# Latent projections and the attention that reads them, joined into one program with a shared instruction order

**Trace summary.** How to read it: one execution, slowest core, us unless ns; L and a number is a source line. 1 busy time by engine, 2 the same in 40 slices (tenths; PEclk the granted TensorE clock), 3 DMA queues, 4 the chain that set the end, 5 groups by cost and what they waited for, 6 DMA issues and landing times. The chain is left out here.

```text
span 964.5 us, 18568 instructions
## 1 busy us (share of the span) xinstructions
PE 799.2 (83%) x6443; PEld 466.3 (48%) x6443; DVE 692.0 (72%) x1066; ACT 572.5 (59%) x1222; POOL 269.9 (28%) x371
## 2 busy tenths in 40 slices
PE   6999775589999999999975779999937688777774
PEld 6788553012222222222224569999935566534443
DVE  4588555989999999999604723253229899888894
ACT  1433222079999999999970345554413465568894
POOL 8333242000000000000000045565324445544440
PEclk9999978579999999999995789999975699986797
DMA  6000003101000100132227622222135000000011
GB/s 195 1 0 0 1 33 131 33 18 33 26 21 24 38 22 22 29 81 78 71 81 231 208 65 77 72 67 78 56 122 143 1 1 0 1 1 9 14 34 34
DMA packets 40047, 51.91 MB, mean 54 GB/s; under 512 B 8456, under 2 KB 31240, under 8 KB 39840
## 3 DMA queue, kind: packets, MB, share of 16 engines
q1 hardware_dynamic: 36224, 40.65, 14.1%
q0 software_dynamic: 3744, 10.23, 3.5%
HBM read 36.90 MB, written 13.77 MB: 53 GB/s over the span
## 5 line engine op out<-in xcount | busy, mean ns | idle before, releaser
L867 DVE TENSOR_REDUCE att_mh<-att_ps_m 128x2 f32<-128x1024 f32 x256 | 295.0, 1220 | 14.8 <-PE att_ps_m L795 14.6
L921 ACT ACTIVATE att_e<-att_ps_s 128x512 f32<-128x512 f32 x512 | 277.1, 596 | 19.9 <-PE att_ps_s L814 11.7
L830 PE MATMUL att_ps_o<-att_e,attn_v 128*32 128x256 f32 x2048 | 164.1, 393 | 6.6 <-ACT att_o L909 6.6
L795 PE MATMUL att_ps_m<-attn_k,attn_q 48*128 48x512 bf16 x512 | 104.7, 406 | 20.9 <-DVE att_mh L867 11.7
L814 PE MATMUL att_ps_s<-attn_q,attn_k 51*128 51x512 bf16 x512 | 101.5, 393 | 9.3 <-ACT att_e L921 8.0
L830 PEld LDWEIGHTS att_ps_o<-att_e,attn_v 128*32 128x32 f32 x2048 | 41.2, 108 | 111.5 <-issue 54.9
L878 POOL CAST att_mp<-att_mf 128x16 bf16<-128x16 f32 x16 | 3.1, 196 | 289.0 <-DVE att_mf L860 289.0
L814 PEld LDWEIGHTS att_ps_s<-attn_q,attn_k 51*128 51x128 bf16 x512 | 25.0, 93 | 117.8 <-ACT att_e L921 110.2
L1275 PE MATMUL moe_banks<-moe_mla 128*128 128x128 f32 x624 | 77.2, 278 | 1.6 <-ACT moe_num L1336 1.5
L1477 DVE TENSOR_TENSOR moe_num<-moe_banks,rw_b 128x256 f32<-128x256 f32 x39 | 16.6, 425 | 84.3 <-PE moe_banks L1285 81.6
L1275 PEld LDWEIGHTS moe_banks<-moe_mla 128*128 128x128 f32 x624 | 73.8, 194 | 2.3 <-issue 1.7
(11 more groups left out here) (264 smaller groups left out, 1390.5 us busy)
## 6 DMA issues: line engine op xcount, KB each, us to landing
rw_w<-w_dram SPq DMA_DIRECT2D x8, 512.0 KB, 4.8
moe_w<-w_dram SPq DMA_DIRECT2D x8, 512.0 KB
rw_w<-moe_results SPq DMA_DIRECT2D x8, 512.0 KB, 9.1
qk_parts<-qkv_part SPq DMA_DIRECT2D x16, 192.0 KB, 2.3
X<-x_dram SPq DMA_DIRECT2D x4, 512.0 KB, 7.9
moe_rows<-moe_mla SPq DMA_DIRECT2D x4, 512.0 KB, 2.9
out_dram<-X SPq DMA_DIRECT2D x8, 256.0 KB, 2.1
attn_q<-qk_parts SPq DMA_DIRECT2D x16, 96.0 KB
```

Of the source, the lines that this page charges most:

```text
L795: mm = pe.matmul(ps_m[:, i % 2, side, :], q[rows, g, c, (s % 2) * 512 + t * P:(s % 2) * 512 + (t + 1) * P], k[rows, g, c, half * 512:(half ...
L830: mm = pe.matmul(ps_o[32 * j:32 * (j + 1), at], v[:, s // 2 % SLOTS, w, j, :], e[:, u % E_SLOTS, j, at], start=w == part == 0, stop=w == U ...
L867: dve.tensor_reduce(mh[:, s % 2, half, :, c, t], ps_m[:, i % 2, :, :], AX.X, ALU.max).then_inc(item_read, 1)
L921: act.activation(e[:, u % E_SLOTS, j, :], ps_s[:, n % BANKS, :], ACT.Exp).then_inc(step_read, 1)
```

**Starting point.**

| | before |
|---|---|
| median of 3 executions | 967.79 us (965.71 to 968.23) |
| profiled execution, its own time | 966.33 us |
| profiled execution, span of the core | 964.5 us |
| PE busy | 799.2 us, 83% |
| DVE busy | 692.0 us, 72% |
| ACT busy | 572.5 us, 59% |
| POOL busy | 269.9 us, 28% |
| TensorE clock granted, mean of the span | 0.898 of full |

**Reference program.**

```python
# x: (2, 1024, 256); H = 16 heads, KPH = 8 per head, LAT = 128
x = x + xattn0(layernorm(x), context)          # phase_xattn0
hs = layernorm(x)
Q = (hs @ q_w + q_b).reshape(B, S, H, HD).transpose(0, 2, 1, 3)
K = (hs @ k_w + k_b).reshape(B, S, H, KPH).transpose(0, 2, 1, 3)
V = (hs @ v_w + v_b).reshape(B, S, H, KPH).transpose(0, 2, 1, 3)
scores = einsum('bhsk,bhtk->bhst', Q[..., :KPH], K) / sqrt(KPH)
attn = softmax(scores, axis=-1)
ao = einsum('bhst,bhtv->bhsv', attn, V)
# then output projection, router, top-2 of 8 experts, residual x + (hs + 0.3 * moe),
# and the second layer: cross attention and a ternary feed-forward part
```

**Modification.**

`phase_qkv` is removed, and its work becomes the class `Projections`, whose steps each engine runs at the head of its own part of `phase_attention`. There is one block instead of two. The projections borrow the attention's seven PSUM banks, the room of the experts' first weights and one slot of `att_e`. TensorE runs the products of chunks 0 and 1 one after the other before the values of either, and all four chunks stand before the first maxima. ScalarE, no longer VectorE, takes query and key products out of PSUM. The inverse roots are made per chunk by GpSimd with a power, no longer by ScalarE's square root and VectorE's reciprocal. SyncE loads groups 0 and 1 before it stores chunks 2 and 3. VectorE makes the low parts of chunk 3 after the first maximum item.

```diff
@@ -525,154 +525,172 @@
-def phase_qkv(nc, X, stats, W, ident, identb, B, qkd):
...
+class Projections:
+    def __init__(self, m, X, stats, W, B, ident, identb, room, spare, ps_s, ps_m, ps_o, qkd):
+        self.X, self.stats, self.W, self.B, self.ident, self.identb, self.qkd = X, stats, W, B, ident, identb, qkd
+        self.ps_s, self.ps_m, self.ps_o = ps_s, ps_m, ps_o
+        size = 2 * 2 * CHUNK
+        parts = PARTS * size // 2
+        self.part = room[:, 0:parts].bitcast(BF16).rearrange("p (s n a c) -> p s n a c", s=2, n=2, a=PARTS)
+        self.xn = room[:, parts:parts + size].rearrange("p (s t d) -> p s t d", s=2, t=4)
+        self.xT = room[:, parts + size:parts + 2 * size].rearrange("p (s k c) -> p s k c", s=2, k=KD)
+        self.full = spare.rearrange("p (s n) c -> p s n c", s=2)
...
+    def bank_of(self, c, n):
+        return (self.ps_s[:, 2, :], self.ps_o[:, :])[n] if c == 2 else self.ps_m[:, min(c, 1), n, :]
+    def values_bank(self, c):
+        return (self.ps_o[:, :], self.ps_m[:, 0, 0, :], self.ps_m[:, 0, 1, :], self.ps_s[:, 0, :])[c]
+    def store(self, sp, c):
+        s, b, at = c % 2, c // 2, (c % 2) * CHUNK
+        sp.wait_ge(self.split_lo, 2 * c + 2)
+        for n in range(2):
+            for side in range(SIDES):
+                sp.dma_start(self.qkd[n, :, side, b, :, at:at + CHUNK].rearrange("a r i -> r a i"),
+                             self.part[side:P:SIDES, s, n, :, :]).then_inc(self.B.stored[s], 16)
+    def turn(self, pe, c):
+        pe.wait_ge(self.normed, c + 1)
+        if c:
+            pe.wait_ge(self.xT_in, c)
+        for t in range(4):
+            for k in range(KD):
+                mm = pe.transpose(self.ps_s[:, k, t * P:(t + 1) * P], self.xn[:, c % 2, t, k * P:(k + 1) * P], self.ident[:, :])
+        mm.then_inc(self.turned, 1)
+    def products(self, pe, c):
+        pe.wait_ge(self.xT_in, c + 1)
+        if c == 2:
+            pe.wait_ge(self.v_placed, 1)
+        if c == 3:
+            pe.wait_ge(self.qk_full, 4)
+        for n in range(2):
+            for k in range(KD):
+                mm = pe.matmul(self.bank_of(c, n), self.W.w[:, n, k, :], self.xT[:, c % 2, k, :], start=k == 0, stop=k == KD - 1)
+        mm.then_inc(self.qk_made, 1)
+    def value_products(self, pe, c):
+        if c == 1:
+            pe.wait_ge(self.qk_full, 2)
+        for t in range(4):
+            for k in range(KD):
+                mm = pe.matmul(self.values_bank(c)[:, t * P:(t + 1) * P], self.xT[:, c % 2, k, t * P:(t + 1) * P],
+                               self.W.w[:, 2, k, :], start=k == 0, stop=k == KD - 1)
+        mm.then_inc(self.v_made, 1)
+    def aggregate(self, dve, c):
+        for t in range(4 * c, 4 * c + 4):
+            dve.bn_aggr(self.mv[:, t, :], self.stats[:, t, :]).then_inc(self.s_aggr, 1)
+    def norm(self, dve, c):
+        dve.wait_ge(self.s_aggr, 4 * c + 4)
+        dve.wait_ge(self.s_rstd, c + 1)
+        if c >= 2:
+            dve.wait_ge(self.turned, c - 1)
+            dve.wait_ge(self.residual, c - 1)
+        for t in range(4):
+            n = 4 * c + t
+            ins = dve.tensor_scalar(self.xn[:, c % 2, t, :], self.X[:, n, :], self.mv[:, n, 0:1], self.rstd[:, n:n + 1],
+                                    ALU.subtract, ALU.mult)
+        ins.then_inc(self.normed, 1)
+    def place_values(self, dve, c):
+        b = c // 2
+        dve.wait_ge(self.v_made, c + 1)
+        for t in range(4):
+            ins = dve.tensor_tensor(self.B.V[:, b * GROUP:(b + 1) * GROUP, (c % 2) * 4 + t, :],
+                                    self.values_bank(c)[:, t * P:(t + 1) * P].rearrange("p (g n) -> p g n", g=GROUP),
+                                    self.W.vb[:, :].rearrange("p (g n) -> p g n", g=GROUP), ALU.add)
+        ins.then_inc(self.v_placed, 1)
+    def rest(self, dve, c):
+        s = c % 2
+        dve.wait_ge(self.split_hi, c + 1)
+        dve.tensor_tensor(self.full[:, s, :, :], self.full[:, s, :, :], self.part[:, s, :, 0, :], ALU.subtract).then_inc(self.rest1, 1)
+    def low_parts(self, dve, c):
+        s = c % 2
+        dve.wait_ge(self.split_mid, c + 1)
+        for n in range(2):
+            dve.tensor_tensor(self.part[:, s, n, 2, :], self.full[:, s, n, :], self.part[:, s, n, 1, :],
+                              ALU.subtract).then_inc(self.split_lo, 1)
+    def inverse_roots(self, pool, c):
+        t = slice(4 * c, 4 * c + 4)
+        pool.wait_ge(self.s_aggr, 4 * c + 4)
+        pool.tensor_scalar(self.root[:, t], self.mv[:, t, 1], EPS, None, ALU.add).then_inc(self.s_var, 1)
+        pool.wait_ge(self.s_var, c + 1)
+        pool.tensor_tensor(self.rstd[:, t], self.root[:, t], self.minus_half[:, :], ALU.pow).then_inc(self.s_rstd, 1)
+    def add_rows(self, pool, c):
+        pool.wait_ge(self.normed, c + 1)
+        for t in range(4):
+            n = 4 * c + t
+            ins = pool.tensor_tensor(self.X[:, n, :], self.X[:, n, :], self.xn[:, c % 2, t, :], ALU.add)
+        ins.then_inc(self.residual, 1)
+    def take_turned(self, act, c):
+        act.wait_ge(self.turned, c + 1)
+        if c >= 2:
+            act.wait_ge(self.v_made, c - 1)
+        act.activation(self.xT[:, c % 2, :, :], self.ps_s[:, 0:2, :], ACT.Copy).then_inc(self.xT_in, 1)
+    def fill(self, act, c):
+        s = c % 2
+        act.wait_ge(self.qk_made, c + 1)
+        if c == 0:
+            act.wait_ge(self.qb_scaled, 1)
+        if c >= 2:
+            act.wait_ge(self.split_lo, 2 * (c - 1))
+        act.activation(self.full[:, s, 0, :], self.bank_of(c, 0), ACT.Identity, bias=self.qb[:, :], scale=self.scale).then_inc(self.qk_full, 1)
+        act.activation(self.full[:, s, 1, :], self.bank_of(c, 1), ACT.Identity, bias=self.W.kb[:, :]).then_inc(self.qk_full, 1)
+    def high_parts(self, act, c):
+        s = c % 2
+        act.wait_ge(self.qk_full, 2 * c + 2)
+        if c >= 2:
+            act.wait_ge(self.B.stored[s], 16 * 2 * SIDES * (c // 2))
+        act.activation(self.part[:, s, :, 0, :], self.full[:, s, :, :], ACT.Copy).then_inc(self.split_hi, 1)
+    def mid_parts(self, act, c):
+        s = c % 2
+        act.wait_ge(self.rest1, c + 1)
+        act.activation(self.part[:, s, :, 1, :], self.full[:, s, :, :], ACT.Copy).then_inc(self.split_mid, 1)
@@ -704,7 +722,7 @@
         eng.wait_ge(sem, n)
-def phase_attention(nc, prefetch, ident, identb, B, qkd, aon, aod):
+def phase_attention(nc, X, stats, prefetch, ident, identb, W, B, room, qkd, aon, aod):
@@ -729,8 +747,10 @@
         item_made, item_read = m.sem("item_made"), m.sem("item_read")
         m_max, m_hi, m_mid, m_parts = m.sem("m_max"), m.sem("m_hi"), m.sem("m_mid"), m.sem("m_parts")
         step_made, step_read, summed, sums_out = m.sem("step_made"), m.sem("step_read"), m.sem("summed"), m.sem("sums_out")
+        identb_in = m.sem("identb_in")
         stored = [m.sem(f"stored{n}") for n in range(SLOTS)]
         OST = GROUP + 1
+        T = Projections(Scope(nc, ctx, "qkv"), X, stats, W, B, ident, identb, room, e[:, 0, :, :], ps_s, ps_m, ps_o, qkd)
         def half_of(s):
@@ -762,7 +782,14 @@
                     sp.dma_start(aon[g * GROWS + j * HD:g * GROWS + (j + 1) * HD, at],
                                  o[32 * j:32 * j + HD, s % SLOTS, :]).then_inc(stored[s % SLOTS], 16)
+            T.store(sp, 0)
+            T.store(sp, 1)
+            for n in range(2):
+                sp.wait_ge(B.stored[n], B.all_stored // 2)
+            B.load(sp, qkd, 0)
             B.load(sp, qkd, 1)
+            T.store(sp, 2)
+            T.store(sp, 3)
             for s in range(STAGES):
                 maxima(s)
                 if s >= 2:
@@ -770,6 +797,7 @@
                 if s == 4:
                     for n in range(2):
                         sp.wait_ge(B.stored[n], B.all_stored)
+                    sp.wait_ge(T.residual, CHUNKS)
                 if s // 2 + 2 < GROUPS:
                     B.load(sp, qkd, s // 2 + 2, (s % 2,))
                 else:
@@ -799,6 +827,8 @@
             def turn(s):
                 n = turn_step(s)
                 pe.wait_ge(m_parts, s + 1)
+                if s == 0:
+                    pe.wait_ge(identb_in, 1)
                 since(pe, step_read, n - BANKS + 1)
                 pe.transpose(ps_s[0:ROWS, n % BANKS, 0:P // 2].bitcast(BF16),
                              mp[:, s % 2, :, :, :, :].rearrange("p s c a n -> p (s c a n)"), identb[:, :]).then_inc(step_made, 1)
@@ -832,8 +862,24 @@
                 if part == 1:
                     mm.then_inc(summed, 1)
+            pe.wait_ge(W.w_in, 16 * W.loads)
+            T.turn(pe, 0)
+            T.turn(pe, 1)
+            T.products(pe, 0)
+            T.products(pe, 1)
+            T.turn(pe, 2)
+            T.value_products(pe, 0)
+            T.value_products(pe, 1)
+            T.products(pe, 2)
+            T.value_products(pe, 2)
+            T.turn(pe, 3)
+            T.products(pe, 3)
+            T.value_products(pe, 3)
+            pe.wait_ge(T.v_placed, 3)
```

(75 more changed lines are left out.)

**Outcome.** Faster: a run takes 1.0% less time than it did.

The changed kernel takes 956.9 us (median of four, 956.5 to 957.87), the kernel before in the same comparison 966.75 us (965.24 to 968.23). The ratio is 0.990, with a 95% interval of 0.988 to 0.992: 9.85 us faster. The profiled execution has a span of 955.1 us against 964.5, at a granted clock of 0.903 against 0.898.

A forecast was written before the change was run, and what follows sets the result against it. The bound was no engine's total but a chain through chunk 1's products and low parts, group 0's reads and the first maximum. Terms 9.7 - 1.3 + 1.3, about 9.7 us gained, gave 958.0 us, between 952 and 964.

The forecast's parts named there:

- The chain: Chunk 1's products, low parts, group 0's reads, first maximum: this bounds the stretch; first maximum near 158, 9.7 us earlier.
- the last landing: After group 0's reads are issued by about 155.8: 2.3 us added until the last read lands, before the first maximum.
- Chunk 1 comes earlier: On TensorE, chunk 1's products directly follow chunk 0's, starting near 131.1 instead of 136.6; the gap was 5.5 us.
- Chunk 1's products: On TensorE, the products of chunk 1 were to take the same 4.8 us as before.
- From the products to the low parts: From chunk 1's products to its low parts: 8.1 us, as before.
- ScalarE reads the products: Moving PSUM reads to ScalarE was claimed to be off the chain; no size given.
- The stores and the block's end leave the chain: Before the first maximum: stores of chunks 2 and 3 and the block's end no longer stand; within the 9.7 us.
- The small terms: Chunk 3's low parts behind the first item cost about 1.3 us; the exponential's table load of 1.28 us goes.
- The attention shifts: The attention behind the first maximum should simply shift with the earlier start; no further gain or loss.
- The rival that did not happen: TensorE does four chunks before the first maximum, 49.8 us at half clock; maximum near 173, 973 us; slower at 0.04.

**Why the prediction was right in size, and where its reasons failed.**

The main cause of the 9.85 us is that the first maximum of the attention starts 10.8 us earlier. Of these, 6.4 us are won before the reads of group 0 are issued, by the order of the work on the engines: with the old orders of TensorE, VectorE and ScalarE put back into the joined program, these reads came 6.1 us later again, and the kernel took 961.9 us, 5.0 us more. The other 4.4 us are won behind the reads, by the joining: the first maximum no longer waits until the stores of chunks 2 and 3 are issued, which is 3.45 of the 4.4 us.

- **The chain, right.** The prediction took a chain through chunk 1's low parts, the reads of group 0 and the first maximum as the bound, and put the first maximum near 158 us; it started at 156.9. It added 2.3 us for the last landing, though its own working for this came out at 1.7; from the end of the issue at 154.8 it took 2.1.
- **Chunk 1 comes earlier, right in size, wrong in cause.** The prediction gave 5.5 us to TensorE's order, because chunk 0's values and the turn of chunk 2 stood between the products of chunks 0 and 1. With that old order alone put back into the joined program, chunk 1's products started 2.8 us later and the first scores only 0.14 us later. With VectorE's old order put back as well, so that it made chunk 2's rows only after it had placed chunk 0's values, the first scores came 6.7 us later than that (6.9 us later than in the changed kernel). So most of the gain hangs on VectorE making those rows early, while the first products run. It is not the rows alone: VectorE's old order also set chunk 1's values and chunk 3's rows ahead of chunk 1's first subtraction, which by the trace is 1.7 of the 6.2 us at chunk 1's low parts. End to end the pair is worth less than at the first scores: 3.8 us from the first turn to the end of the span, and 1.9 us between the medians (961.5 and 959.7).
- **How the late rows held chunk 1.** In the trace with the two old orders the turn of chunk 2 waits 2.34 us for VectorE, and chunk 1's products, whose data were there, start only after it. In the Trainium skill, "TensorE: Matmul & The Clock Gate", section "Step-by-step: what each phase is for", matmuls stay in program order, and only weight loads are pulled ahead. The trace agrees: the products behind the waiting turn did not pass it. TensorE's new order with late rows was no way out either. The first scores then came at 69.6 us after the first turn, against 63.4, because ScalarE made chunk 1's middle parts only behind a copy that needed the late values' room (5.05 us idle; 3.1 us at the low parts), because chunk 3 came late (1.5 us), and by a slow store (1.3 us) that has nothing to do with it. That was tried with one ScalarE order only.
- **Chunk 1's products, too large by 1.2 us.** The prediction kept the 4.8 us of the kernel before. They took 3.6 us: TensorE did not stop in front of them and the granted clock was 1.00 throughout, where in the kernel before it was 0.50 for the first 1.9 us, behind an idle time of 2.27 us and a turn. With TensorE's old order and late rows it was 0.50 again for the first 2.0 us and the products took 4.7 us; with TensorE's old order and early rows, where the turn stood in front of them but did not wait, they took 3.6 us.
- **From the products to the low parts, too small by 0.7 us.** The prediction kept the 8.1 us of the kernel before. In the changed kernel chunk 1's products end near 134.2 and the low parts at 142.97, 8.8 us, since the products now come before ScalarE and VectorE are free. This is the slack in which TensorE's order lost its worth.
- **ScalarE reads the products, wrong.** The prediction called this off the chain. With VectorE reading them again, and the rows early, chunk 1's low parts came 2.1 us and the first scores 2.2 us later; about 0.5 us of this was a lower clock in chunk 0's products, so the reads cost an estimated 1.6 us. The median of 958.2 us does not tell it from the changed kernel's 956.9. With late rows no gain was seen: the first scores stood at 69.7 with VectorE's reads and at 70.3 with ScalarE's, but ScalarE's order differed too, so this pair does not isolate the reads.
- **The stores and the block's end leave the chain, right.** With the first maximum made to wait for the issue of the stores of chunks 2 and 3 again it came 3.45 us later, and the kernel took 960.2 us. The other 1 us of this half is what is left over for the end of the block. It was not isolated, but it lies where the block ended: in the kernel before the first maximum starts 1.20 us after the last store's issue, with the wait alone put back 0.31 us.
- **The small terms, right.** Chunk 3's low parts behind the first item cost 1.2 us from the first maximum to the first scores (27.86 us, and 26.66 with them ahead of it); the time end to end did not show it, 956.75 us. The first exponential used to start 2.01 us after the first scores and now starts after 0.70, without a table load; the load ahead of the square root, at 117.89 us in the kernel before, is gone too. In the Trainium skill, "ScalarE: Activation LUTs", section "Table sets: the hidden batching unit", copy-like functions are in every table set, which fits: ScalarE's copies and identities leave the exponential's table in place, and the square root, which displaced it, is gone.
- **The attention shifts, nearly.** At the first exponential the gain is 10.87 us, at the last sums 10.2, at the end of the span 9.35. No run isolated where the missing 1.5 us went. The 0.9 us behind the last sums lie within the spread: that stretch is the same code in all kernels and took 461.1 to 465.2 us in the nine traces. The attention also gives back some of a late start: the three kernels whose first scores came 6.1 to 6.9 us after the changed kernel's had their last sums only 4.6 to 5.4 us after its.
- **The rival that did not happen.** A program that took all four chunks at half clock would have reached 973 us. The granted clock from the first turn to the first maximum was 0.88, against 0.79 before, with TensorE busy for 27.9 of its 35.6 us instead of 31.5 of 46.4.

The prediction of 958.0 us lay 1.1 us from the measured 956.9, and part of that closeness is luck. The 5.5 us were the right size for a reason that did not hold. The misses also pulled against each other: chunk 1's products started 0.5 us earlier than it said and took 1.2 us less, the way from them to the low parts took 0.7 us more, so the first maximum came 1.1 us early; and in the profiled executions 1.5 us were given back behind the first exponential.

**What to carry to other kernels.**

When an engine in order waits between two independent pieces, look at what the instruction in front of it waits for before moving the piece itself: here eight short transposes waited for rows that another engine could have made 6 us earlier. Put back each engine's order by itself and then in pairs, because orders on different engines can hide each other's cost: TensorE's old order cost 0.14 us at the first scores alone, and 6.9 us together with VectorE's. When two blocks are joined, count what the old boundary kept ahead of the first instruction; here it was 3.5 us of DMA issues that nothing yet needed.

**What the runs showed of the hardware.**

- In two of the nine traces (chunk 3's low parts ahead, and TensorE's new order with late rows) one of the sixteen stores of 192 KB took 1.67 us to issue instead of 0.62, and landed in 3.8 us instead of 2.3. The reads behind it came 1.1 and 1.3 us late. In a third trace (the wait for the stores) one landed in 4.1 us after an ordinary issue. Nothing in the traces names the cause.
- The cross attention ahead of the change is the same code in all kernels, yet the first turn started at 121.4 to 121.6 us in six traces and at 123.1 to 123.3 in three. In each of the three late ones VectorE's first reduction waited 3.7 us for TensorE's scores where it waits 2.0 us in the changed kernel's trace. With one trace of each kernel it is open whether this goes by the execution or by the kernel. A median that differs by 2 us can therefore stand beside a trace that differs by 0.1 us in the stretch at issue.
- TensorE's granted clock was 0.50 (1.2 GHz) for 1.9 to 2.0 us at chunk 1's products in the kernel before and in the trace with TensorE's old order and late rows, where it had stood idle 2.27 and 2.34 us ahead of the turn of chunk 2. It was 1.00 (2.4 GHz) in the changed kernel and with TensorE's old order alone, where it had not stopped there. The same products took 4.79 and 4.70 us in the first two, and 3.59 and 3.60 us in the others.
